# Folding W_in into the first graph layer's weights, and moving features and router into the last gather phase

## The edit

The kernel multiplies W_in by the first layer's W_agg and W_self once, and b_in likewise, so that the input layer does one product per tile instead of two; its results are evicted, with the bias, by VectorE instead of ScalarE, and the tiles that are kept for the self product are now the transposed normal rows. 472 instead of 464 of the 784 record columns go through matmuls. In the last gather phase each step also does, for the tile finished two steps earlier, the layer-norm scale (with a shift, a subtraction and three Newton steps on 128 x 1 columns instead of a square root on ScalarE), the feature row, its store, its transpose, the router's two products and the logits; the separate stage for these is dropped. The one-hot matrices of the item table become float16.

```diff
-PE_COLS = 464
+PE_COLS = 472
...
# TensorE: fused weights, once
+            for bank, w in ((4, wg), (5, ws)):
+                for k in range(KC):
+                    for m in range(KC):
+                        ins = pe.matmul(banks[bank][:, k * C:(k + 1) * C], win_t[:, m, k * P:(k + 1) * P],
+                                        w[:, m * C:(m + 1) * C], start=(m == 0), stop=(m == KC - 1))
+            ins.then_inc(products_fused, 1)
+            pe.wait_ge(weights_fused, 1)
             with pe.Fori(0, BODIES) as i:
                 transposes(i, IN_BANK)
-                for q, (a, z) in enumerate(PAIRS):
...
-                            for k in range(KC):
-                                ins = pe.matmul(banks[M_BANK[q]][:, at:at + P],
-                                                win3[:, k, m * P:(m + 1) * P], xr4[:, t, k],
-                                                start=(k == 0), stop=(k == KC - 1))
-                    ins.then_inc(m_done, 1)
-                g_products(i, 0, m_evac)
+                g_products(i)
...
# VectorE: evictions of the input layer
+            dve.wait_ge(weights_fused, 1)
+            with dve.Fori(0, BODIES) as i:
+                dve.wait_ge(g_free, CREDIT + i)
+                for q, (a, z) in enumerate(PAIRS):
+                    dve.wait_ge(g_done, NPAIR * i + (q + 1))
+                    nc.vector.tensor_tensor(g3[:, a:z],
+                                            banks[G_BANK[q]][:, 0:(z - a) * C]
+                                            .rearrange("p (t c) -> p t c", c=C),
+                                            g_bias.unsqueeze(1).to_broadcast([P, z - a, C]), ALU.add)\
+                        .then_inc(g_evac, 1)
...
# TensorE: in the steps of the last gather phase
+            FRONT = {4: turn_features, 9: router_products, 13: logit_products}
...
# VectorE: in the steps of the last gather phase
+                def tile_scale(f):
+                    at = [f * 12 + (CREDIT + 2)]
+
+                    def chained(ins):
+                        ins.then_inc(stat_ready, 1)
+                        at[0] = at[0] + 1
+                        go(dve, stat_ready, at[0])
+
+                    go(dve, stat_ready, at[0])
+                    chained(nc.vector.tensor_scalar(row_var, row_mv[:, 1:2], EPS, None, ALU.add))
+                    nc.vector.tensor_scalar(row_half, row_var, -0.5, None, ALU.mult)
+                    chained(nc.vector.tensor_scalar(row_rs.bitcast(I32), row_var.bitcast(I32), 1, None,
+                                                    ALU.arith_shift_right))
+                    chained(nc.vector.tensor_scalar(row_rs.bitcast(I32), row_rs.bitcast(I32), -1.0,
+                                                    float(0x5F3759DF), ALU.mult, ALU.add))
+                    for _ in range(3):
+                        chained(nc.vector.scalar_tensor_tensor(row_nm, row_rs, row_half, row_rs, ALU.mult,
+                                                               ALU.mult))
+                        chained(nc.vector.scalar_tensor_tensor(row_rs, row_nm, 1.5, row_rs, ALU.add,
+                                                               ALU.mult))
...
+                def tile_features(f):
+                    tile = tile_of(f)
+                    dve.wait_ge(stat_ready, f * 12 + (CREDIT + 12))
+                    dve.wait_ge(f_stored, f * 16 + 16)
+                    nc.vector.tensor_scalar(feat, selfp[:, bass.ds(tile * C, C)], row_rs, row_nm,
+                                            ALU.mult, ALU.add).then_inc(feat_ready, 1)
...
+                FRONT = {0: tile_scale, 1: tile_shift, 2: tile_features, 6: features_turned,
+                         11: router_hidden, 14: router_logits}
+                if last:
+                    PARTS[16] = tile_stats
...
# item table
-        item_lo, item_hi = ([acc[:, (2 * w + r) * EROW * P:(2 * w + r) * EROW * P + EROW * width]
-                             .rearrange("p (b c) -> p b c", b=EROW) for r in range(2)]
+        item_lo, item_hi = ([acc[:, (2 * w + r) * EROW * P:(2 * w + r) * EROW * P + EROW * width // 2]
+                             .bitcast(F16).rearrange("p (b c) -> p b c", b=EROW) for r in range(2)]
```

More of the change, by code:

```diff
@@ L11 @@
 I32 = mybir.dt.int32
+I16 = mybir.dt.int16
 P = 128
@@ L20 @@
 TOP_K = 2
+CODE = 0x3C00
 EPS = 1e-5
@@ L158, in gnn_moe @@
         row_stat, deg, row_mv = nmr[:, 0:6], nmr[:, 6:8], nmr[:, 8:10]
+        row_rs, row_nm, row_var, row_half = (nmr[:, r:r + 1] for r in range(10, 14))
         tile_u, tile_h_t = (win[:, r * C:(r + 1) * C] for r in range(2))
@@ L162, in gnn_moe @@
         tile_io3 = tile_io.rearrange("p (t c) -> p t c", c=C)
+        feat, feat_t = (wg[:, 2 * KC * C + r * C:2 * KC * C + (r + 1) * C] for r in range(2))
+        feat3 = feat.rearrange("p (t c) -> p t c", c=C)
+        hid_t = wg[:, KC * C + 3 * P:KC * C + 4 * P]
         key_col, tile_no, rank_col = (rank_cols[0:NT, r:r + 1] for r in range(3))
@@ L191, in gnn_moe @@
         part_b = tables[:, COLS:2 * COLS]
+        FUSE0 = 2 * BODY * C - 2 * C - KC * P
+        win_t = gath[:, FUSE0:FUSE0 + KC * C].rearrange("p (m c) -> p m c", m=KC)
+        b_wide = gath[:, FUSE0 + KC * C:FUSE0 + KC * C + KC * P].rearrange("p (m c) -> p m c", m=KC)
+        assert 3 * COLS + HCOLS <= FUSE0 and 2 * BODY * C - FUSE0 == KC * C + KC * P
+        g_bias = onehot[:, 0:C]
         iota_h = gath[:, 2 * BODY * C:2 * BODY * C + IW // 2].bitcast(F16)
@@ L266, in gnn_moe @@
         item_no, eslot_lo, eslot_hi = (room(ITEMS) for _ in range(3))
+        item_h = room(ITEMS // 2).bitcast(F16)
+        item_code = room(ETILES // 2).bitcast(F16)
         eslot_i, etemp_i = (room(ITEMS).bitcast(I32) for _ in range(2))
@@ L289, in gnn_moe @@
         NE = NT * EXPERTS
-        logits, gates, rank, beat = (misc[:, r * NE:(r + 1) * NE] for r in range(4))
+        logits = ws[:, 0:NE]
+        gates, rank, beat = (misc[:, r * NE:(r + 1) * NE] for r in range(3))
         topv = misc[:, 4 * NE:4 * NE + NT]
@@ L347, in gnn_moe @@
         t_evac = sem("t_evac")
-        m_done = sem("m_done")
-        m_evac = sem("m_evac")
+        b_widened = sem("b_widened")
+        win_turned = sem("win_turned")
+        win_t_ready = sem("win_t_ready")
+        products_fused = sem("products_fused")
+        weights_fused = sem("weights_fused")
         g_done = sem("g_done")
@@ L382, in gnn_moe @@
         stat_ready = sem("stat_ready")
+        feat_ready = sem("feat_ready")
+        feat_turned = sem("feat_turned")
+        feat_t_ready = sem("feat_t_ready")
+        hid_done = sem("hid_done")
+        hid_ready = sem("hid_ready")
         router_in = sem("router_in")
@@ L424, in gnn_moe @@
         CREDIT = 1
[L425 to L427 removed]
+        credited = (feat_t_ready, hid_ready, y_free[0], y_free[1], t_done, tile_h_ready, tile_g_evac, stat_ready, t_evac, h_kept,
+                    g_free, self_done, g_evac,
+                    self_evac, lg_evac, first_added, body_done)
         N_CONSTS = 10
@@ L489, in _, with start_step @@
             sp.wait_ge(slots_ready, 1)
-            def start_step(l, i, between):
+            def start_step(l, i, early, late):
                 for b in range(RING):
                     if b == 3:
-                        between()
+                        early()
+                    if b == 10:
+                        late()
                     at = sp.value_load(turn_slot[:, bass.ds(i * RING + b, 1)],
@@ L498, in start_step, with nothing @@
                     sp.sem_inc(turn_go, 1)
+            def nothing():
+                pass
             def tile_of(f):
@@ L526, in load_tile, with store_features @@
                 sp.dma_start(tile_io3, x_tiles[:, bass.ds(at, 1), :]).then_inc(x_reloaded, 16)
-            start_step(LAYERS - 1, 0, lambda: sp.wait_ge(tile_stored, 16 * ((LAYERS - 1) * NT + 1)))
-            with sp.Fori(1, STEPS) as i:
-                start_step(LAYERS - 1, i, lambda: load_tile(i - 1))
+            def store_features(f):
+                to = tile_of(f)
+                sp.wait_ge(feat_ready, f + 1)
+                sp.dma_start(f_tiles[:, bass.ds(to, 1), :], feat3).then_inc(f_stored, 16)
+            start_step(LAYERS - 1, 0, lambda: sp.wait_ge(tile_stored, 16 * ((LAYERS - 1) * NT + 1)),
+                       nothing)
+            start_step(LAYERS - 1, 1, lambda: load_tile(0), nothing)
+            with sp.Fori(2, STEPS) as i:
+                start_step(LAYERS - 1, i, lambda: load_tile(i - 1), lambda: store_features(i - 2))
             load_tile(STEPS - 1)
+            store_features(STEPS - 2)
+            store_features(STEPS - 1)
             sp.wait_ge(self_done, CREDIT + LAYERS * STEPS)
@@ L546, in _ @@
                 .then_inc(ffn_weights, 16)
[L547 to L557, removed]
             with sp.Fori(0, ESTEPS) as i:
@@ L731, in _ @@
                     .then_inc(counts_copied, 1)
+            act.wait_ge(weights_in, 16 * (2 + 2 * LAYERS + 2))
```

(177 more changed lines are left out.)

88 lines of the change are left out of this document (15 added, 73 removed).

## The program it belongs to

```
u = layernorm(x)                                  # 6250 nodes x 256
h = u @ W_in + b_in
for l in range(3):                                # 100000 edges
    agg = segment_sum(h[src], dst) / max(deg, 1)
    h = relu(agg @ W_agg[l] + h @ W_self[l] + b_hid[l])
x = x + h @ W_out + b_out
f = layernorm(x)                                  # the features
logits = softmax(relu(f @ router_w1 + router_b1) @ router_w2 + router_b2)
top 2 of 6 experts for each node; an expert is three 256 x 256 layers
x = x + sum over the 2 of routing_weight * expert(f)
```

## The kernel as it stood

| what | us |
|---|---|
| median of 3 runs (lowest to highest) | 4064.69 (4062.88 to 4066.77) |
| profiled execution, its time / its span | 4061.7 / 4059.2 |
| busy: TensorE, VectorE, ScalarE, GpSimd | 3117.4, 2514.0, 679.6, 2785.8 |
| gathers on GpSimd (L637): 2346, busy / idle before them | 2223.4 / 744.5 |
| one link of the item chain: GpSimd L660, TensorE L1207 (14 matmuls) | 2.05, 3.33 |
| granted TensorE clock, mean share of full speed | 0.846 |

### Its profile

How to read it: one execution, slowest core, us unless ns; L and a number is a source line. 1 busy time by engine, 2 the same in 40 slices (tenths; PEclk the granted TensorE clock), 3 DMA queues, 4 the chain that set the end, 5 groups by cost and what they waited for, 6 DMA issues and landing times.

```text
span 4059.2 us, 99294 instructions
## 1 busy us (share of the span) xinstructions
PE 3117.4 (77%) x12136; PEld 1923.2 (47%) x12137; DVE 2514.0 (62%) x6413; ACT 679.6 (17%) x1408; POOL 2785.8 (69%) x2944
## 2 busy tenths in 40 slices
PE   6699987777777877777777777677777777768993
PEld 3665544434444443444444444344444444448993
DVE  9259976555555555555555555566666556656666
ACT  0589960000000000000000000000000000023551
POOL 0777747777777776777777777677777777616672
PEclk9899988888888788888778788788888888878997
DMA  3110013333333333333333333333333333331226
GB/s 96 37 28 0 1 47 112 112 112 112 112 112 112 112 112 100 112 112 113 112 112 112 112 112 112 99 112 113 110 111 112 111 111 110 94 119 55 91 91 222
DMA packets 206122, 404.53 MB, mean 100 GB/s; under 512 B 59408, under 2 KB 123664, under 8 KB 205904
## 3 DMA queue, kind: packets, MB, share of 16 engines
q0 software_dynamic: 132832, 335.11, 28.9%
q1 hardware_dynamic: 66688, 60.89, 4.6%
q10 hardware_dynamic: 6384, 6.42, 0.5%
HBM read 355.91 MB, written 46.31 MB: 99 GB/s over the span
## 4 chain that ended last, share of the span: by engine, by line
DMA 34%; PE 26%; issue 13%; DVE 8%; ACTq 7%; POOL 5%; DVEq 4%; ACT 2%; SPq 1%; POOLq 0%
DMA gath<-g_rows,tables 32%; PE bank L1115 7%; PE bank L1028 6%; ACTq L841 5%; POOL gath L637 5%; PE bank L1234 5%; DVE acc L1596 2%; PE bank L1245 2%; DVEq L1586 2%; DVE selfp L1341 1%; PE bank L1004 1%; PE bank L1125 1%; DMA hT_all<-expert_rows 1%; PE bank L1088 1%; ACT gath L757 1%
## 5 line engine op out<-in xcount | busy, mean ns | idle before, releaser
L637 POOL DMA_INDIRECT gath<-g_rows,tables x2346 | 2223.4, 948 | 744.5 <-ACTq L844 557.3
L1115 PE MATMUL bank<-gath,onehot 128*128 x4998 | 1930.7, 498 | 727.2 <-SPq L498 381.5
L1115 PEld LDWEIGHTS bank<-gath,onehot 128*128 128x128 f32 x4998 | 953.0, 227 | 1597.6 <-issue 1564.2
L1596 DVE TENSOR_TENSOR acc<-acc,bank 128x257 f32 x2499 | 1050.4, 420 | 659.4 <-PE bank L1115 463.1
L1508 DVE TENSOR_TENSOR onehot<-bank,tables 128x1152 f32<-128x1152 f32 (+1 forms) x294 | 379.3, 1291 | 494.5 <-PE bank L1115 357.5
L831 ACT COPY misc<-hT_all 128x256 f32 x147 | 59.4, 404 | 2891.2 <-PE bank L1115 2153.2
L623 POOL DMA_INDIRECT records<-selfp x320 | 317.7, 993 | 197.9 <-issue 100.5
L1028 PE MATMUL bank<-selfp 128*128 128x512 f16 x1856 | 310.5, 328 | 1.2 <-ACT selfp L800 0.8
L1028 PEld LDWEIGHTS bank<-selfp 128*128 128x128 f16 x1856 | 176.3, 97 | 135.0 <-ACT selfp L800 13.3
L800 ACT ACTIVATE selfp<-selfp,tables 128x128 f16<-128x128 f16 x464 | 222.4, 479 | 1.5 <-PE bank L1028 1.5
L1234 PE MATMUL bank<-acc 128*128 128x128 f32 x1664 | 205.5, 277 | 0.1
(11 more groups left out here) (284 smaller groups left out, 1983.9 us busy)
## 6 DMA issues: line engine op xcount, KB each, us to landing
gath<-g_rows,tables POOLq DMA_INDIRECT x2346
g_rows<-wg SPq DMA_DIRECT2D x98, 128.0 KB
hT_all<-expert_rows SPq DMA_DIRECT2D x14, 896.0 KB, 11.6
acc<-in_x SPq DMA_DIRECT2D x7, 896.0 KB, 11.2
g_rows<-gath SPq DMA_DIRECT2D x7, 896.0 KB
wg<-in_x SPq DMA_DIRECT2D x49, 128.0 KB
features<-gath SPq DMA_DIRECT2D x7, 896.0 KB, 4.1
out_rows<-selfp ACTq DMA_DIRECT2D x7, 896.0 KB, 9.1
```

The costliest lines, as they stand in the source:

```text
L637: pool.indirect_dma_start(gath3[:, j % RING, 0:C], None, g_dram[l % 2], bass.IndirectOffsetOnAxis(ap=slot_src[:, j:j + 1], axis=0))\
L1115: pe.matmul(banks[bank_of(b)][:, 0:AW], onehot3[:, b], gath[:, bass.ds(place, AW)], start=True, stop=True).then_inc(summed, 1)
L1596: nc.vector.tensor_tensor(acc[:, row], acc[:, row], banks[bank_of(b)][:, 0:AW], ALU.add)\
```

## Forecast, written ahead of the run

The prediction took VectorE to become the limit of the last gather phase, at about 22.8 us a step: 130 us lost against 105 us saved, 25 us slower, so 4090 us, between 4010 and 4155.

## Timing with the edit

Run time went up by 2.8%.

The changed kernel took 4177.79 us (median of 4 runs, 4176.22 to 4178.22) against 4064.43 us before: a ratio of 1.0278, with a 95% interval of 1.0260 to 1.0296. It is 113 us slower.

What follows compares the result with a forecast made beforehand.

Steps and rivals of the forecast that it cites:

- the savings: Before and behind the last gather phase: 44 us at the input layer, 46 at features and router, 15 at item matmuls; together 105.
- That credit: Last gather phase, VectorE: true waits for TensorE of some 1.3 us a step, set against 4.1 us of new work.
- The chain: Last gather phase, VectorE: ten tiny operations waiting for each other, 0.42 us apart, about 3.6 us a step.
- Feature row, evictions and logits, less a dropped copy: Last gather phase, VectorE: about 0.9 us a step added, partly hidden behind additions; the dropped copy gives 0.4 us back.
- The rival that fell: Last gather phase: VectorE and TensorE stop each other; moving the transposes later would cut 1 to 2 us a step.
- The start: Input layer before the first gather: about 49 us less on TensorE, eight more table columns give back about 5, leaving 44.
- The router stage: Behind the last gather products: the feature and router stage goes, a tail of about 20 us stays; 46 us saved.
- The item tables: Item stage: float16 matmuls shorten a chain of fourteen links, leaving GpSimd's 2.05 us in each; 15 us saved.

## Review

### Why the prediction was wrong

**The main cause.** The kernel got 113 us slower (4064.43 to 4177.79 us) mainly because a chain of ten one-column operations, all but one waiting for an operation before it, was put into every step of the last gather phase, all behind one addition of VectorE. The phase went from 982.6 to 1180.6 us. With nine of the chain's operations left out it took 1057.7 us. With the same operations spread behind nine additions, and the feature row and router later in the step, it took 1018.0 us and the kernel 4012.47 us; with only the chain moved together again it took 1146.6 us and the kernel 4144.20 us. So some 129 us of the 198 us are the chain's place. Where the feature row and the router stand, and in which bank, is worth another 34 us (1180.6 - 1146.6), and 35 us (1018.0 - 982.6) remained with everything spread.

**Direction and range.** Slower was forecast, but by 25 us, and the range ended at 4155 us. The last phase cost 198 us and not 130, and the savings, with 4.5 us lost in the first two phases, came to 81 us and not 105.

**The step that failed: a wait was counted as slack.** The prediction charged VectorE with 4.1 us of new work a step, set 1.3 us of waits for TensorE against it and got a step of 22.8 us, 2.8 us longer. That credit was not there: the step got 4.04 us longer. VectorE's additions waited for TensorE 71.5 us in 600 us of the phase after the change (411 additions, 2.9 us a step of 17) and 69.9 us before (502 additions, 2.4 us a step), so the waits were not used up. The run that shows it best is the one that took the kernel with the spread chain and put only the chain together again: 2.8 us more between two additions (3.45 instead of 0.65) made the step 2.6 us longer (128.6 us over 49 steps), and VectorE waited for TensorE as long as before in each step (4.5 and 4.4 us, additions and one-hot builds).

Why the waits give nothing back is a reading of traces and code that no run isolated: while VectorE is in the chain it frees none of the few PSUM banks that TensorE sums turns into (it can be four turns ahead), TensorE comes to a stand, and afterwards VectorE waits for TensorE to catch up. Both waits are in the trace of the kernel before already (TensorE for VectorE 107.0 us, VectorE for TensorE 69.9 us, in the same 600 us).

**A second term was mis-sized, and part of the agreement is luck.** The chain was priced at 3.6 us a step. It took 3.0 us between two additions (3.67 us apart instead of 0.65) and cost the step 2.5 to 2.6 us. Feature row, evictions and logits, less a dropped copy, were priced at 0.5 us a step, which the credit would have covered whole; with nine of the chain's operations left out the phase was still 75.1 us longer, 1.5 us a step. That 4.1 us without the credit comes so near the measured 4.04 us is these two errors against each other.

**The rival that fell.** In the changed kernel TensorE stands 3.97 us before the transposes of the feature row, the most striking wait of the profile. With these transposes moved three turns later into another bank the kernel took 4184.92 us, no better than 4177.79: TensorE's waits for VectorE were 159.5 us in 600 us instead of 155.9, under another name. That wait was the shadow of the chain: TensorE stood until the addition behind it instead.

**Amount of work.** VectorE was busy 361 us in 600 us of the last phase after the change, 363 us before, and 399 us with the chain spread. An engine that was busy 60% of the time held up the step, by the place of its operations. The Trainium skill, VectorE: DVE Perf Modes, § Rules for kernel authors, advises for chained operations to reduce their count and not the semaphores, as each operation flushes the pipeline in any case. By that rule the kernels with the chain spread and together, which run the same operations on VectorE, should cost the same; they differ by 131.7 us. In the trace linked operations start 0.29 to 0.37 us apart and unlinked ones 0.06 to 0.07 us.

**The savings.** The start was forecast right, 44 us, and measured at 44.2, but not for the stated reason alone: TensorE's shorter input layer let GpSimd's 312 scatters become the end of that stage (67.1% of the chain of waits there). The last scatter starts at 512.8 us, behind TensorE's last product for the table columns (510.2 us), so a larger gain on TensorE would not have shown: the close agreement is in part luck. The router stage gave 37.5 us instead of 46. About half of what is missing lies ahead of the tail, since the last tile product in the steps ended 19.4 us behind the last gather and not 15.3; the tail behind it took 24.7 us and not 20, and runs the chain twice with nothing beside it. The item tables gave 3.6 us instead of 15. There the matmuls did get shorter, but VectorE's one-hot builds became the limit, as most of them now run into GpSimd's multiplication; the last section has their numbers. With features and router left behind the last phase and the rest of the change made, the kernel took 4020.57 us, so these parts are worth 43 us by themselves.

**What stays open.** The 35 us that remain with everything spread, and the 34 us for the early feature row and router, were not split further. TensorE's granted clock, a mean between its two levels (1.2 and 2.4 GHz), was 0.74 of full speed in the 600 us with the chain together and 0.78 with it spread, and its products with W_self took 535 ns instead of 396, 0.6 us a step; how much of that is in the 2.6 us was not separated. The clock explains little of the longer step against the kernel before: the matmuls of the gather sums took 486 ns there (clock 0.83) and 480 ns after the change (0.80).

### What to carry to other kernels

Before serial work goes into a pipelined step, look where its waits would stand, not only at the engine's busy share: a chain of tiny dependent operations cost nearly its whole length in one place here (2.6 of 2.8 us), and little with one link behind each operation that was there anyway. Don't count a wait of engine A for B as slack where B waits for A in the same step. When a long wait is removed and the time doesn't move, look for the same microseconds under another name.

### What the runs showed of the hardware

An operation on one column that waits for nothing disappears behind a 128x257 addition: two additions start 0.65 us apart with two of them between (3006.31 and 3006.96 us in the changed kernel) or with none (3017.77 and 3018.42). In a chain each starts 0.29 to 0.37 us behind the one before.

VectorE builds the one-hot matrices of the item table in two sizes. The smaller build got slower in the changed kernel; the larger (128x896) stayed at 1081 and 1078 ns. The smaller one before and after (count | busy us, mean ns | idle before):

```profile
L1724 DVE TENSOR_TENSOR acc<-iota_f,acc 128x728 f32<-128x728 f32 x14 | 17.3, 1235 | 13.7 <-PE bank L1207 13.4 <-DVE onehot L1715 0.4
L1749 DVE TENSOR_TENSOR acc<-iota_f,acc 128x728 f16<-128x728 f32 x14 | 28.3, 2024 | 0.3 <-DVE onehot L1740 0.3
```

Float16 is not the reason. These are the first two small builds of the kernel before, in float32, and GpSimd's multiplication between them:

```profile
3636.57 0.92 DVE L1724 TENSOR_TENSOR acc<-iota_f,acc 128x728 f32<-128x728 f32 x1 [0.35 <-DVE onehot L1715]
3637.68 2.06 POOL L660 TENSOR_TENSOR acc<-acc 128x728 f32<-128x728 f32 x1 [81.85 <-DVE acc L1724]
3638.40 2.11 DVE L1724 TENSOR_TENSOR acc<-iota_f,acc 128x728 f32<-128x728 f32 x1
```

The same in the changed kernel, in float16:

```profile
3757.37 0.92 DVE L1749 TENSOR_TENSOR acc<-iota_f,acc 128x728 f16<-128x728 f32 x1 [0.34 <-DVE onehot L1740]
3758.49 2.06 POOL L680 TENSOR_TENSOR acc<-acc 128x728 f16<-128x728 f16 x1 [36.04 <-DVE acc L1749]
3759.21 2.12 DVE L1749 TENSOR_TENSOR acc<-iota_f,acc 128x728 f16<-128x728 f32 x1
```

In both kernels a small build that starts while GpSimd stands takes 0.92 us, and one that starts with 1.34 us of GpSimd's multiplication still to run takes 2.11 to 2.12 us. In the kernel before VectorE waited for TensorE between builds, and nine of its fourteen small builds took 0.92 us; in the changed kernel only the first did. So a small build that starts during the multiplication is held up by it, in either type. The Trainium skill, SBUF — State Buffer, § Who interferes with whom, says that a VectorE instruction with two SBUF inputs contends with a GpSimd instruction that reads SBUF; these numbers agree, though no run isolated what the two share.
